# Graph layers with four LSTM passes: epsilon and the mean's sign move to POOL, input and forget terms become one operation

## The chip, the cores and the metric

One Trainium2 chip, eight cores. Every core gets 16 of the 128 graphs of the batch and runs the same program; nothing is exchanged between cores. The metric is the device time of the slowest core in microseconds, as the median of several runs. TensorE is called PE below, VectorE DVE, ScalarE ACT, GpSimd POOL and the DMA queue's engine SP.

## What is computed

The input x holds 128 graphs of 128 nodes with 128 features. Four layers follow one another, each on a normalised, clipped copy of x, each added to x:

```
for layer in (gated_messages, three_part_adjacency, gcn_and_lstms, attention):
    h = maximum((x - mean(x)) / sqrt(var(x) + 1e-5), 0)     # over the features
    x = x + layer(h)

# gcn_and_lstms: two graph convolutions, then for p = 1..4
#   windows of p nodes run through LSTM p from a zero state; the last hidden
#   state replaces the last node of its window
g = x_t @ Wih.T + h @ Whh.T + bias;  i, f, gg, o = split(g, 4)
c = sigmoid(f) * c + sigmoid(i) * tanh(gg)
h = sigmoid(o) * tanh(c)
```

## The kernel before

A core's 16 graphs are four chains of four graphs (numbers 0 to 3), a tile is [128 partitions, 4 x 128] in fp32. The stages are `const` (weights and masks), `front` (the first two layers and the third norm), `gcn`, `lstm` (passes 1 and 2, by chain), `pair` (pass 3, two chains side by side), `last` (pass 4, by chain) and `att`. Each stage is a set of named steps on each engine, for example `4.3ig` in `last` on DVE: pass 4, fourth position, product of input gate and candidate.

The order of each engine's queue is written out by hand as a table, `PLAN`: every step of every chain has a number, and `program_order` sorts the steps by it. Nothing else orders the work. Every step waits, through semaphores, for the steps whose results it reads, and an engine takes its steps strictly in the order of the table. So a step that isn't ready holds all that stands behind it on its engine. PE's queue interleaves the four chains so that one chain's products run while DVE and ACT work on another's cell.

A norm takes five steps for four graphs: `st` (statistics, DVE, four instructions), `ag` (mean and variance, DVE, four), `ve` (DVE, two: minus the mean, variance plus epsilon), `rs` (POOL, power of minus one half), `nb` (POOL, minus mean times that). ACT's `h` then scales, shifts and clips, one instruction for each graph. There are four norms for every chain; the very first is split in two halves for chain 0 (`fst`, `fag`, `fve`, `frs`, `fnb`), which arrives first.

An LSTM position takes four ACT activations `i`, `g`, `f`, `o` out of PSUM, then on DVE `ig` = (ti + 1) * tg, `fc` = (tf + 1) * c, `c` = fc / 2 + ig, then ACT's `tc` = tanh(c / 2), DVE's `h` = (to + 1) * tc, and PE's recurrent products for the next position (line 1103). A sigmoid is taken as a tanh of half the argument, which is why one is added. Position 0 has no forget term. The cell of pass 1 is 512 wide, of pass 2 256, of pass 3 336 (a pair), of pass 4 128.

PE's first real work is in `front`: bias products `outb` and `inb` (line 1021) that read `identr` and `ebL`, then the transposes `hT` (line 983). 21 products on a constant tile (line 991) run ahead of these. `ebL` is made by DVE on line 630.

Of the kernel before, what the change touches and what calls it, by code (L numbers as in the profile page):

```python
# [23 lines left out]
ALU = mybir.AluOpType  # L24
# [21 lines left out]
def lstm_names(stage):  # L46
# [4 lines left out]
    for p, s in LSTM_STEPS[stage]:  # L51
# [11 lines left out]
        dve += ([at + "ig", at + "fc"] if s else []) + [at + "c", at + "h"]  # L63
        if last and stage == "lstm":
# [9 lines left out]
        "act": ["fh0", "semH", "Wg0H", "W1H", "W2H"],  # L74
        "dve": ["warm", "fst", "fag", "identr", "out0", "half", "in0", "out1", "fve", "in1", "a_out", "ebH", "ebL",
                "colsum", "rsL", "a_in", "biasH", "biasL", "gb", "W4H", "bgH", "bgL", "w2", "w2r", "W3H", "gbIF",
                "gbO", "w2b", "maskr", "w1", "w1r"],
        "pool": ["zero", "ident", "ones", "frs", "fnb", "sem1", "dg", "sem0", "semL", "Wg0L", "W1L", "W4L", "W2L",
                 "W3L"],
# [42 lines left out]
        "lstm": {
# [5 lines left out]
        },  # L128
        "pair": {
# [3 lines left out]
        },  # L133
        "last": {
# [5 lines left out]
        },  # L140
        "att": {
# [139 lines left out]
def graph_layers_kernel(nc, x, graph, gate_cols, rows, sem_gcn_w, wih_t, whh_t, lstm_b, att_w, out):  # L281
# [4 lines left out]
    with ctx:  # L286
# [202 lines left out]
        def _(pool):  # L489
# [777 lines left out]
```

## Time and profile before

| | before |
|---|---|
| median of three runs | 161.16 us (160.3 to 161.32) |
| the profiled execution's own time | 159.68 us |
| its span on the core that is traced (core 1) | 157.9 us |
| spans of the eight cores | 156.4 to 157.9 us |
| PE busy | 146.8 us, 93% |
| DVE busy | 124.0 us, 79% |
| ACT busy | 120.6 us, 77% |
| POOL busy | 30.3 us, 19% |

The rows below come from one profiled execution. Its page and each view are of core 1, the slowest. A timeline row is start, duration, engine, line, operation, tiles; "x4" behind it means four instructions in a row, and a bracket says how long the engine stood idle ahead of it and who ended that. PE's clock was granted in full (1.00) until 150 us.

### The profile page before, as it was taken

The page shows a single profiled execution, that of the slowest core. Times are in us where ns is not written, and L with a number is a line of the kernel's source. Part 1 is how long each engine was busy: PE and PEld are TensorE (multiplying, and loading weights), DVE is VectorE, ACT ScalarE, POOL GpSimd, SP SyncE. Part 2 cuts the span into 40 slices and gives each one's busy share as a digit, 9 for nine tenths or more (in the row PEclk, how much of TensorE's full clock was granted, in tenths as well). Part 3 has the DMA queues.
Part 4 walks back from the last instruction along what each step waited for, and adds up shares of the span by engine and source line. Part 5 has one row for each costly group of instructions (what it writes and reads, how often), then busy time and mean ns, then how long its engine had stood idle before and what let it go on. Part 6 is the DMA issues. An engine that isn't in the chain of part 4 may idle for free.

```text
span 157.5 us, 2879 instructions; the slowest of 8 cores (156.4 to 157.9 us)
## 1 busy us (share of the span) xinstructions
PE 146.8 (93%) x929; PEld 122.6 (78%) x929; DVE 124.0 (79%) x431; ACT 120.6 (77%) x321; POOL 30.3 (19%) x54
## 2 busy tenths in 40 slices
PE   6989989699999999999999999899999998989991
PEld 2455556598899998889899988689899998756681
DVE  2594999879957172886998698987697999898994
ACT  3068789996795829988997676845979999989980
POOL 1193155032653008300000000000000032133000
PEclk9999999999999999999999999999999999999999
DMA  3688910000000000000000000000000000000125
GB/s 79 171 195 188 305 52 6 0 0 0 0 6 0 0 0 6 0 0 0 4 0 0 0 2 0 4 0 2 0 0 4 0 0 4 0 0 2 33 77 158
DMA packets 7183, 5.12 MB, mean 32 GB/s; under 512 B 768, under 2 KB 6144, under 8 KB 7168
## 3 DMA queue, kind: packets, MB, share of 16 engines
q1 hardware_dynamic: 7168, 4.94, 11.8%
q8 instruction: 7, 0.11, 0.3%
q14 instruction: 8, 0.07, 0.2%
HBM read 3.89 MB, written 1.05 MB: 31 GB/s over the span
## 4 chain that ended last, share of the span: by engine, by line
PE 59%; ACT 14%; DVE 13%; DMA 5%; POOL 3%; SPq 2%; issue 2%; DVEq 0%; POOLq 0%; ACTq 0%
PE bank L1103 14%; PE bank L1089 7%; PE bank L1097 7%; PE bank L1091 7%; DMA xin<-in_x 5%; ACT h L846 4%; PE bank L1056 3%; ACT z L907 3%; PE bank L1064 2%; PE bank L1083 2%; PE bank L1078 2%; POOL rs L494 2%; PE bank L1045 2%; DVE xin L833 2%; DVE st L565 2%
## 5 line engine op out<-in xcount | busy, mean ns | idle before, releaser
L907 ACT ACTIVATE z<-bank,gb 128x128 f32<-128x128 f32 (+3 forms) x102 | 42.2, 459 | 8.2 <-PE bank L1103 5.1
L1103 PE MATMUL bank<-e,WhhT 128*128 128x128 f32 (+2 forms) x160 | 29.5, 331 | 0.1
L494 POOL TENSOR_TENSOR rs<-ve,half 128x4 f32<-128x4 f32 (+1 forms) x17 | 17.2, 1011 | 53.4 <-DVE ve L576 46.0
L1103 PEld LDWEIGHTS bank<-e,WhhT 128*128 128x128 f32 x160 | 23.3, 191 | 3.8 <-DVE e L774 0.3
L1089 PE MATMUL bank<-hH,WihH 128*128 128x256 f32 (+2 forms) x72 | 22.1, 324 | 0.2 <-ACT z L907 0.2
L846 ACT ACTIVATE h<-x,nb,rs 128x128 f32<-128x128 f32 x48 | 20.0, 486 | 2.7 <-POOL nb L498 2.7
L1091 PE MATMUL bank<-hH,WihL 128*128 128x256 f32 (+2 forms) x72 | 20.5, 299 | 0.0
L1097 PE MATMUL bank<-hL,WihH 128*128 128x256 f32 (+2 forms) x72 | 17.0, 300 | 0.0
L1089 PEld LDWEIGHTS bank<-hH,WihH 128*128 128x128 f32 x72 | 13.6, 189 | 1.1 <-ACT z L907 0.6
L1091 PEld LDWEIGHTS bank<-hH,WihL 128*128 128x128 f32 x72 | 13.6, 189 | 0.5
L846 ACT ACTIVATE h<-xin,nb,rs 128x128 f32<-128x128 f32 x16 | 6.7, 483 | 7.2 <-POOL nb L498 7.1
L1097 PEld LDWEIGHTS bank<-hL,WihH 128*128 128x128 f32 x72 | 11.6, 189 | 0.5
L553 POOL MEMSET wh<- 128x4 f32 x4 | 0.4, 104 | 58.5 <-DVE e L757 58.5
L1056 PEld LDWEIGHTS bank<-mats,z 128*128 128x128 f32 x96 | 11.3, 192 | 0.2
L1056 PE MATMUL bank<-mats,z 128*128 128x128 f32 x96 | 11.4, 275 | 0.0
L565 DVE BATCH_NORM_STATS2 st<-x 128x6 f32<-128x128 f32 x48 | 10.4, 279 | 0.2
L774 DVE SCALAR_TENSOR_TENSOR e<-z,tc 128x128 f32<-128x128 f32 (+2 forms) x20 | 7.1, 357 | 3.0 <-ACT tc L934 1.4
L774 DVE SCALAR_TENSOR_TENSOR u<-z,tc 128x512 f32<-128x512 f32 (+3 forms) x14 | 7.2, 519 | 2.3 <-ACT tc L915 1.9
L907 ACT ACTIVATE e<-bank,gb 128x128 f32<-128x128 f32 (+2 forms) x20 | 8.4, 427 | 0.7 <-PE bank L1103 0.6
L749 DVE SCALAR_TENSOR_TENSOR wh<-z 128x128 f32<-128x128 f32 (+2 forms) x20 | 7.2, 358 | 2.2 <-ACT z L907 2.1
L749 DVE SCALAR_TENSOR_TENSOR e<-z 128x512 f32<-128x512 f32 (+3 forms) x14 | 7.3, 520 | 1.4 <-ACT z L907 1.2
L891 ACT ACTIVATE z<-bank 128x384 f32<-128x384 f32 x16 | 7.5, 490 | 0.9 <-PE bank L1045 0.8
(143 smaller groups left out, 341.4 us busy)
## 6 DMA issues: line engine op xcount, KB each, us to landing
xin<-in_x SPq DMA_DIRECT2D x8, 128.0 KB, 5.8
WihT<-in_wih_t SPq DMA_DIRECT2D x1, 1024.0 KB, 11.5
out<-xin SPq DMA_DIRECT2D x8, 128.0 KB, 1.8
WhhT<-in_whh_t SPq DMA_DIRECT2D x1, 768.0 KB, 9.0
rows_bc<-in_rows SPq DMA_DIRECT2D x1, 320.0 KB, 6.3
mats<-in_sem_gcn_w SPq DMA_DIRECT2D x1, 320.0 KB, 9.6
graph_t<-in_graph SPq DMA_DIRECT2D x1, 256.0 KB, 5.2
attW<-in_att_w SPq DMA_DIRECT2D x1, 64.0 KB, 8.2
```

Source lines behind the costliest of these rows:

```text
L494: return g.tensor_tensor(rs[c][:, of], ve[c][:, 0, of], half[:, of], ALU.pow)
L565: ins = v.bn_stats(st[c][:, b, :], src[c][:, b, :])
L749: v.scalar_tensor_tensor(out=(ig_ if s else cc)[:, 0:n], in0=ti_[:, 0:n], scalar=1.0, in1=tg_[:, 0:n], op0=ALU.add, op1=ALU.mult).then_inc ...
L774: v.scalar_tensor_tensor(out=dst, in0=a, scalar=1.0, in1=b, op0=ALU.add, op1=ALU.mult).then_inc(done, 1)
L846: ins = a(dst[c][:, b, :], src[c][:, b, :], ACT.Relu, bias=nb[c][:, b:b + 1], scale=rs[c][:, b:b + 1])
L891: a(z[c][:, b, :, :], (bankA, bankB)[b % 2][c][:, 0:3 * P].rearrange("p (k n) -> p k n", k=3), ACT.Copy).then_inc(done, 1)
L907: return a(dst, src, ACT.Tanh, bias=gb[:, p - 1, which:which + 1], scale=(1.0 if which == G else 0.5) * (1.0 if p == 1 else 0.5))
L1056: ins = mm_(bankA[c][:, b * P:(b + 1) * P], z[c][:, b, k, :], semW[:, k, :], start=False, stop=k == 2, skip_group_check=True)
L1089: mm_(dst, high[:, which * P:(which + 1) * P], xH, start=which in opens, stop=False, skip_group_check=True)
L1091: ins = mm_(dst, low[:, which * P:(which + 1) * P], xH, start=False, stop=False, skip_group_check=True)
L1097: ins = mm_(dst, high[:, which * P:(which + 1) * P], xL, start=False, stop=closes, skip_group_check=True)
L1103: ins = mm_(dst, weights[:, which * P:(which + 1) * P], x_, start=False, stop=True, skip_group_check=True)
```

## The change

Three things are edited.

1. `ve` is gone from `front` and `att`. POOL does `va` (variance + epsilon) and `ng` (mean times -1) ahead of `rs`, in that order on the same engine. `rs` waits for `va`. The half norm of chain 0 that stands in `const` (`fve`) stays on DVE.
2. `ig` and `fc` become `igfc`: the gate tiles lie so that input and forget gate are neighbours (`tif`), as are candidate and old cell (`tgc`), and one instruction of double width writes both products. It waits for `f`, the later of the two gates; `ig` waited only for `g`. The cell of passes 2 to 4 now lives in `tgc`.
3. All numbers of `PLAN` are new, so the order on every engine is another.

```
             if s:
                 pe += [at + "rig", at + "rfo"]
-        dve += ([at + "ig", at + "fc"] if s else []) + [at + "c", at + "h"]
+        dve += ([at + "igfc"] if s else []) + [at + "c", at + "h"]
...
-        "dve": ["st0", "ag0", "ve0", "gz", "g", "e", "u", "x1", "st1", "ag1", "ve1", "h1L", "x2", "st2", "ag2", "ve2"],
-        "pool": ["rs0", "nb0", "rs1", "nb1", "rs2", "nb2"],
+        "dve": ["st0", "ag0", "gz", "g", "e", "u", "x1", "st1", "ag1", "h1L", "x2", "st2", "ag2"],
+        "pool": ["va0", "ng0", "rs0", "nb0", "va1", "ng1", "rs1", "nb1", "va2", "ng2", "rs2", "nb2"],
...
         "pe": {
             "const": {
-            "warm1": (1370,), "warm0": (4279,), "colsum": (8051,),
+            "warm1": (1350,), "warm0": (4259,), "colsum": (6400,),
...
+                if what == "va":
+                    pool.wait_ge(*after(stage, "dve", c, "ag" + tag))
+                    g.tensor_scalar(ve[c][:, 0, of], mv[c][:, of, 1], EPS, None, ALU.add).then_inc(done, 1)
+                if what == "ng":
+                    pool.wait_ge(*after(stage, "dve", c, "ag" + tag))
+                    g.tensor_scalar(ve[c][:, 1, of], mv[c][:, of, 0], -1.0, None, ALU.mult).then_inc(done, 1)
                 if what == "rs":
                     pool.wait_ge(*after_const("dve", "half"))
-                    pool.wait_ge(*after(stage, "dve", c, "ve" + tag))
+                    pool.wait_ge(*after(stage, "pool", c, "va" + tag))
...
-                elif what == "fc":
+                elif what == "igfc":
                     dve.wait_ge(*after(stage, "act", c, at + "f"))
-                    v.scalar_tensor_tensor(out=fc_[:, 0:n], in0=tf_[:, 0:n], scalar=1.0,
-                                           in1=cc[:, 0:n], op0=ALU.add, op1=ALU.mult).then_inc(done, 1)
+                    v.scalar_tensor_tensor(out=igfc_[:, 0:2 * n], in0=tif_[:, 0:2 * n], scalar=1.0,
+                                           in1=tgc_[:, 0:2 * n], op0=ALU.add, op1=ALU.mult).then_inc(done, 1)
```

The order at the start, on DVE, from the first work on the graph's tile to the sums of its columns. The number behind a name is the chain's. Before:

```order
L627 CAST ebH<-graph_t 128x256
L565 BN_STATS st_1<-xin_1 128x6 x4
L630 TENSOR_TENSOR ebL<-graph_t,ebH 128x256
L570 BN_AGGR mv_1<-st_1 128x2 x4
L575 TENSOR_SCALAR ve_1<-mv_1 128x4
L576 TENSOR_SCALAR ve_1<-mv_1 128x4
L636 MEMSET share_r 128x128
```

The same place of the changed kernel:

```order
L634 CAST ebH<-graph_t 128x256
L624 TENSOR_SCALAR scr_in<-graph_t 128x128
L624 TENSOR_SCALAR scr_out<-graph_t 128x128
L575 BN_STATS st_1<-xin_1 128x6 x4
L580 BN_AGGR mv_1<-st_1 128x2 x4
L640 CAST identr<-ident 128x128
L637 TENSOR_TENSOR ebL<-graph_t,ebH 128x256
L643 MEMSET share_r 128x128
```

`ebL` has moved behind the four aggregates of chain 1 and the cast of the identity, which stood much earlier; the statistics of chain 1, which wait for their input, stand ahead of `ebL` in both.

The order near the end, on ACT, around the last tanh of a cell (line 945, in the changed kernel 954). `h` is the normed copy of x (line 846, now 854), `z` from a bank is a copied transpose (961, now 970), `wh` the attention's product (964, now 973). Before:

```order
L907 ACTIVATE z_0<-bank1,gb 128x128
L961 ACTIVATE z_2<-bank4 128x256
L945 ACTIVATE tc_0<-e2_0 128x128
L961 ACTIVATE z_2<-bank5 128x256
L964 ACTIVATE wh_2<-bank4 128x2x129
L846 ACTIVATE h_3<-x1_3,nb_3,rs_3 128x128 x4
L961 ACTIVATE z_3<-bank6 128x256
L969 ACTIVATE z_1<-z_1,nm_1 128x128 x2
```

The changed kernel:

```order
L915 ACTIVATE z_2<-bank5,gb 128x128
L954 ACTIVATE tc_2<-z_2 128x128
L970 ACTIVATE z_1<-bank2 128x256
L970 ACTIVATE z_1<-bank3 128x256
L854 ACTIVATE h_3<-x1_3,nb_3,rs_3 128x128 x4
L970 ACTIVATE z_3<-bank6 128x256
L973 ACTIVATE wh_1<-bank2 128x2x129
L973 ACTIVATE wh_1<-bank3 128x2x129
L970 ACTIVATE z_3<-bank7 128x256
L973 ACTIVATE wh_3<-bank6 128x2x129
L854 ACTIVATE h_0<-x1_0,nb_0,rs_0 128x128 x2
```

Before, chain 0 finished its LSTMs last, with chains 1 and 2 well into the attention. Now chain 2 is last, close behind chain 0, and the attention of chain 1 has only begun.

## Rows read from the trace of the kernel before

**Rows 1.** The page's busy times: busy us, share, instructions of each engine.

```profile
PE 146.8 (93%) x929; PEld 122.6 (78%) x929; DVE 124.0 (79%) x431; ACT 120.6 (77%) x321; POOL 30.3 (19%) x54
```

**Rows 2.** Windows by stage: length, then busy us of each engine, clock, DMA.

```profile
10.29:20.00 9.71, 9.71 (x48) 6.41 (x48) 7.25 (x42) 6.95 (x19) 3.51 (x6) 1.00 0.78 221
20.00:50.00 30.00, 27.90 (x177) 23.32 (x177) 26.45 (x122) 24.97 (x64) 11.30 (x16) 1.00 0.03 11
50.00:90.00 40.00, 40.00 (x272) 37.04 (x271) 27.72 (x63) 31.89 (x68) 6.12 (x7) 1.00 0.00 1
...
112.00:135.00 23.00, 22.21 (x191) 21.74 (x190) 20.57 (x79) 21.01 (x76) 2.83 (x7) 1.00 0.01 1
135.00:150.00 15.00, 13.79 (x85) 9.97 (x84) 13.45 (x47) 14.28 (x47) 2.86 (x5) 1.00 0.03 9
```

**Rows 3.** PE's waits: line, who released it, total us, times, longest.

```profile
PE bank L983 <- ACT h L846: 1.3, 2, 0.7
PE bank L1045 <- ACT z L891: 1.2, 1, 1.2
```

**Rows 4.** Timeline of DVE and PE around PE's first real product.

```profile
6.00 0.22 DVE L633 CAST identr<-ident 128x128 fp32r<-128x128 f32 x1
...
9.35 0.49 DVE L565 BATCH_NORM_STATS2 st<-xin 128x6 f32<-128x128 f32 x2 [0.89 <-DMA xin<-in_x]
...
9.76 0.48 DVE L630 TENSOR_TENSOR ebL<-graph_t,ebH 128x256 fp32r<-128x256 f32 x1
10.15 0.36 DVE L570 BATCH_NORM_AGGREGATE mv<-st 128x2 f32<-128x6 f32 x4
10.29 0.49 PE L1021 MATMUL bank<-ebH,identr 128*128 128x512 f32 x1 [1.18 <-DVE ebL L630]
```

**Rows 5.** DVE by line and shape: total busy us, mean ns of one, idle.

```profile
L753 DVE SCALAR_TENSOR_TENSOR wh<-e 128x128 f32<-128x128 f32 x12 | 3.4, 284 | 0.0
L815 DVE SCALAR_TENSOR_TENSOR z<-z 128x512 f32<-128x512 f32 x4 | 2.8, 692 | 0.1
L576 DVE TENSOR_SCALAR ve<-mv 128x4 f32<-128x4 f32 x15 | 2.4, 162 | 0.0
L753 DVE SCALAR_TENSOR_TENSOR wh<-e 128x256 f32<-128x256 f32 x4 | 1.7, 422 | 0.1
```

**Rows 6.** Timeline of DVE and POOL, the second norm of chain 0.

```profile
21.41 0.37 DVE L570 BATCH_NORM_AGGREGATE mv<-st 128x2 f32<-128x6 f32 x4
...
22.94 0.16 DVE L576 TENSOR_SCALAR ve<-mv 128x4 f32<-128x4 f32 x1
...
23.24 1.01 POOL L494 TENSOR_TENSOR rs<-ve,half 128x4 f32<-128x4 f32 x1 [1.30 <-DVE ve L576]
...
24.15 0.69 DVE L721 SCALAR_TENSOR_TENSOR x<-u,xin 128x512 f32<-128x512 f32 x1
...
24.32 0.58 POOL L498 TENSOR_TENSOR nb<-ve,rs 128x4 f32<-128x4 f32 x1
```

**Rows 7.** Timeline of POOL: its short instructions with nothing beside them.

```profile
9.50 0.45 POOL L528 TENSOR_TENSOR a_sem<-graph_t,ident 128x128 f32<-128x128 f32 x1
...
130.14 0.10 POOL L553 MEMSET wh<- 128x4 f32 x1
130.27 0.20 POOL L498 TENSOR_TENSOR nb<-ve,rs 128x4 f32<-128x4 f32 x1
```

**Rows 8.** Timeline of DVE and PE, a cell of pass 3 and its products.

```profile
97.20 0.51 DVE L774 SCALAR_TENSOR_TENSOR e<-z,tc 128x336 f32<-128x336 f32 x1 [0.21 <-ACT tc L934]
...
97.76 1.11 PE L1103 MATMUL bank<-e,WhhT 128*128 128x336 f32 x3
```

**Rows 9.** Timeline of ACT from the last cell's tanh to its last instruction.

```profile
138.74 0.31 ACT L945 ACTIVATE tc<-e 128x128 f32<-128x128 f32 x1
...
140.22 1.65 ACT L846 ACTIVATE h<-x,nb,rs 128x128 f32<-128x128 f32 x4 [0.20 <-POOL nb L498]
...
142.62 0.36 ACT L964 ACTIVATE wh<-bank 128x258 f32<-128x258 f32 x1
142.93 0.38 ACT L961 ACTIVATE z<-bank 128x256 f32<-128x256 f32 x1
...
153.56 0.38 ACT L973 ACTIVATE z<-bank 128x256 f32<-128x256 f32 x1 [0.28 <-PE bank L983]
```

More of the change, by code:

```diff
@@ L73 @@
         "pe": ["warm1", "warm0", "colsum"],
[L74 to L79, printed above, removed]
+        "act": ["fh0", "semH", "W2H", "Wg0H", "W1H"],
+        "dve": ["half", "warm", "fst", "fag", "fve", "ebH", "in0", "out0", "identr", "ebL", "colsum", "rsL", "in1",
+                "a_in", "out1", "a_out", "biasH", "biasL", "gb", "gbO", "W4H", "w2", "gbIF", "W3H", "w2r", "bgH",
+                "bgL", "w1", "w1r", "w2b", "maskr"],
+        "pool": ["zero", "ident", "frs", "ones", "fnb", "sem0", "sem1", "dg", "semL", "W2L", "W3L", "W1L", "Wg0L",
+                 "W4L"],
     },
@@ L372, in graph_layers_kernel @@
         ti, tg, to = ([t[:, k * COLS:(k + 1) * COLS] for t in z_flat] for k in range(3))
-        tc, c2 = per_chain("tc", [COLS]), flat_of(e2)
-        ig, fc = ([t[:, k * COLS // 2:(k + 1) * COLS // 2] for t in u2] for k in range(2))
-        tf, hs = ([t[:, k * COLS // 2:(k + 1) * COLS // 2] for t in flat_of(e1)] for k in range(2))
+        tc, c1 = per_chain("tc", [COLS]), flat_of(e2)
+        tif, tgc, igfc = ti, tg, u2
+        hs = [t[:, COLS // 2:COLS] for t in flat_of(e1)]
         y0, y1 = ([t[:, :].rearrange("p (b n) -> p b n", b=GB) for t in tiles] for tiles in (tg, tc))
@@ L398, in flat_phases @@
             return t[:, lo:hi, :, :].rearrange("p j b w -> p (j b w)")
-        ti2, tg2, to2, tc2, c22 = ti[0::2], tg[0::2], to[0::2], tc[0::2], c2[0::2]
-        ig2, fc2 = u2[0::2], u2[1::2]
-        tf2, hs2 = flat_of(e1)[0::2], flat_of(e1)[1::2]
+        n2 = 2 * GB * (P // 3)
+        tif2, tgc2 = ([t[:, 0:2 * n2] for t in z_flat[k::2]] for k in range(2))
+        igfc2 = [t[:, 2 * n2:4 * n2] for t in z_flat[1::2]]
+        to2, tc2, hs2 = to[0::2], tc[0::2], flat_of(e1)[1::2]
         x3, ah = x1, h
@@ L590, in norm_stats @@
                     aggregates(c, graphs).then_inc(done, 1)
-                if what == "ve":
-                    dve.wait_ge(*after(stage, "dve", c, "ag" + tag))
-                    mean_and_var(c, graphs).then_inc(done, 1)
             def const(step, c, done):
@@ L686, in front @@
                 what, tag = step[:2], step[2:]
-                if what in ("st", "ag", "ve"):
+                if what in ("st", "ag"):
                     if what == "st" and tag != "0":
@@ L777, in lstm @@
             def lstm(step, c, done):
-                tiles = [t[c] for t in (ti, tg, tf, to, tc, c2, ig, fc, hs, H)]
+                tiles = [t[c] for t in (tif, tgc, igfc, to, tc, c1, hs, H)]
                 lstm_cell("lstm", step, c, tiles, done)
             def pair(step, k, done):
-                tiles = [t[k] for t in (ti2, tg2, tf2, to2, tc2, c22, ig2, fc2, hs2, H2)]
+                tiles = [t[k] for t in (tif2, tgc2, igfc2, to2, tc2, (None,) * 2, hs2, H2)]
                 lstm_cell("pair", step, k, tiles, done)
@@ L793, in last @@
                 else:
-                    tiles = [t[c] for t in (ti, tg, tf, to, tc, c2, ig, fc, hs, H)]
+                    tiles = [t[c] for t in (tif, tgc, igfc, to, tc, c1, hs, H)]
                     lstm_cell("last", step, c, tiles, done)
@@ L914, in lstm @@
                     act.wait_ge(*after("lstm", "dve", c, at + "c"))
-                    a(tc[c][:, 0:n], c2[c][:, 0:n], ACT.Tanh, scale=0.5).then_inc(done, 1)
+                    a(tc[c][:, 0:n], c1[c][:, 0:n] if p == 1 else tgc[c][:, n:2 * n], ACT.Tanh, scale=0.5
+                      ).then_inc(done, 1)
                     return
-                which, dst = {"i": (I, ti), "g": (G, tg), "f": (F, tf), "o": (O, to)}[what]
+                which, dst = {"i": (I, ti[c]), "g": (G, tg[c]), "f": (F, tif[c][:, n:]), "o": (O, to[c])}[what]
                 if p == 1:
@@ L926, in lstm @@
                     act.wait_ge(*after_const("dve", "gbIF", "gbO"))
-                gate(dst[c][:, 0:n], src, p, which).then_inc(done, 1)
+                gate(dst[:, 0:n], src, p, which).then_inc(done, 1)
             def pair(step, k, done):
@@ L944, in last @@
                     act.wait_ge(*after("last", "dve", c, at + "c"))
-                    a(tc[c][:, 0:n], c2[c][:, 0:n], ACT.Tanh, scale=0.5).then_inc(done, 1)
+                    a(tc[c][:, 0:n], tgc[c][:, n:2 * n], ACT.Tanh, scale=0.5).then_inc(done, 1)
                     return
-                which, dst = {"i": (I, ti), "g": (G, tg), "f": (F, tf), "o": (O, to)}[what]
+                which, dst = {"i": (I, ti[c]), "g": (G, tg[c]), "f": (F, tif[c][:, n:]), "o": (O, to[c])}[what]
                 at_0 = (COLS // 2 if which in (G, O) else 0) + s % 2 * n
```

82 lines of the change are left out of this document (42 added, 40 removed), and 165 rows, old and new, of tables (PLAN, STEPS).

## The prediction, made before the changed kernel was run

> **What bounds the kernel now.** I read the page first: PE is at work for 146.8 us of about 158, far more than DVE, ACT or POOL [rows 1]. A share over the whole span hides where PE waits, so the windows by stage came next [rows 2]. From its first real product at 10.29 us [rows 4] to 20 us and from 50 to 90 us PE doesn't pause at all. From 20 to 50 us it stands idle for 30.00 - 27.90 = 2.1 us, from 112 to 135 us for 0.8 us. From 135 us on nothing is clearly the bound: ACT is at work for 14.28 of 15 us, PE for 13.79, DVE for 13.45. The list of waits names the pauses between 20 and 50 us: PE waits for a normed h from ACT (0.7 us the longest), and once 1.2 us for ACT to copy z out of a bank [rows 3]. So there are three places where a change can act: when PE starts, the 2.1 us of pauses up to 50 us, and the tail that ACT sets. Work taken off DVE or put on POOL between these places lies beside a full PE.
>
> **Part 1, the start: +0.6 us.** DVE holds PE back here. The statistics of chain 1 wait for their input and end at 9.35 + 0.49 = 9.84 us, `ebL` ends at 9.76 + 0.48 = 10.24 us, PE starts at 10.29 us [rows 4]. In the new order the four aggregates (0.36 us) and the cast `identr` (0.22 us) stand between the statistics and `ebL`. The statistics' input comes no sooner, so 9.84 + 0.36 + 0.22 + 0.48 = 10.90 us and PE starts at about 10.95 us, 0.66 later; a little overlap of neighbours on DVE makes it 0.6. The moved `half` and `fve` make chain 0's first h earlier, but PE can't use it before `ebL`. What hides the delay if anything does is the later pauses: up to 20 us PE is full [rows 2], so it is carried whole to there. Bounds 0 to 0.66.
>
> **Part 2, pauses up to 50 us: -0.4 us.** The steps `ve` leave DVE's queue. Their price there was not their length but their place: for the second norm of chain 0 the aggregates end at 21.41 + 0.37 = 21.78, `ve` only at 22.94 + 0.16 = 23.10, and `rs` starts at 23.24, 1.46 us after the aggregates [rows 6]. On POOL nothing stands in the way, but two more instructions do. No row shows this operation on POOL. From below I bound it by the memset of the same four columns, 0.13 us from its start to the next start, from above by the 128 wide product, 0.45 us [rows 7]. Four columns are near the memset, and `nb`, also four columns, takes 0.20, so I take 0.17 each. With 0.14 us from DVE to POOL, as 23.10 to 23.24 shows [rows 6], `rs` then starts about 0.5 us after the aggregates, this norm 0.96 us earlier. Where `ve` had followed the aggregates at once, little is gained or lost: 0.16 us and a little for the first of the two against 0.34. The two named pauses are together 0.7 + 1.2 = 1.9 us [rows 3]. One of them is a wait for ACT that was busy with another chain's h, which an earlier norm moves but doesn't shorten. I give back 0.4 of 1.9 and keep 0 and 1.9 as bounds.
>
> **Part 3, DVE's own work: 0.** Twenty cells (12 of width 128, 4 of 256, 4 of 336) merge two instructions. At 128 wide, 2 x 284 ns become 422 ns, a saving of 146 ns; at 256 wide, 2 x 422 become 692 ns, 152 ns [rows 5]; at 336 I take the same 150. Together 20 x 0.15 = 3.0 us. The 15 full pairs `ve` are 15 x 162 ns = 2.4 us, the second of a pair lying over the first [rows 5]. DVE loses 5.4 of 124 us. Between 50 and 90 us DVE is busy for 27.72 of 40 us and PE for all 40 [rows 2]: PE hides it, and it is worth nothing there. If that cover were gone it would be worth its share, which is the first rival. POOL gets at most 30 x 0.45 = 14 us more on top of 30.3 and stays far from full.
>
> **Part 4, the tail: +0.2 us.** After the last tanh of a cell at 138.74 us ACT needs until 153.56 + 0.38 = 153.94 us, 15.2 us [rows 9]. In the new order more attention work stands behind that tanh: by count 12 of the 16 h instructions instead of 8, 8 copied transposes instead of 5, 8 `wh` instead of 6. At 1.65 / 4 = 0.41 us for an h and 0.3 us for the others, as 142.62 to 142.93 shows [rows 9], that is 4 x 0.41 + 5 x 0.3 = 3.1 us more. In exchange the last tanh comes earlier. If ACT sets the pace ahead of it, by those same 3.1 us; if PE does, by the PE work that went behind the last recurrent product, by count 12 transposes and `wh` products of about 0.11 us, 1.3 us. ACT's 14.28 of 15 us [rows 2] speaks for the first, its 21.01 of 23 against PE's 22.21 for the second. Some 0.7 us of small idle pieces in the 15.2 us, such as 0.20 and 0.28 [rows 9], can be filled. So the tail is worth between 1.8 - 0 = +1.8 and 0 - 0.7 = -0.7 us. I take +0.2, nearer to the ACT end.
>
> **A rule against the change.** In the row of `nb` at 24.32 us it takes 0.58 us and ends at 24.90; the DVE instruction beside it reads two tiles and ends at 24.15 + 0.69 = 24.84 [rows 6]. With nothing beside it `nb` takes 0.20 us [rows 7]. So POOL was held for 0.38 us until DVE was through. The Trainium skill, SBUF — State Buffer, section "Who interferes with whom", says that a DVE instruction with two SBUF inputs and a GpSimd instruction that reads SBUF exclude each other for the whole of the one that began. By that rule the trace agrees, and both edits make it worse: twice as many POOL instructions that read, and DVE instructions twice as long. With this rule at full price the sum would be that of the second rival below, without it the +0.4 us of this sum.
>
> **Sum.** +0.6 - 0.4 + 0 + 0.2 = +0.4 us. The profiled execution has a time of 159.68 us around its span of 157.9 and lies 1.5 us under the median of 161.16; its sum is 160.1, and against the median it is 161.5 us.
>
> **Rivals.**
> - *Faster: the relief counts.* Between 20 and 50 us DVE is busy for 26.45 of 30 us and from 112 to 135 for 20.57 of 23 [rows 2], near enough to full for queueing to be what delays each chain. Then the pauses of 1.9 us close and the tail takes its lower bound: +0.6 - 1.9 - 0.7 = -2.0 us, 159.2 us. Against it: the pauses name ACT, not DVE.
> - *Slower: POOL is held by DVE.* Each norm now has two more reading instructions, each open to a hold of 0.3 to 0.4 us as shown. The four norms of a chain lie one behind another: 4 x 2 x 0.3 = 2.4 us if no cover is left, 161.5 + 2.4 = 163.9 us. It decides as soon as a norm's `va` and `ng` cost more than the queueing they replace, about 0.5 us each. For it: the rows above. Against it: 50 to 112 us has no norm that PE waits for.
> - *Slower: the wide cell is late.* In pass 3 only two pairs alternate. The cell's h ends at 97.71 us and its products start at 97.76 [rows 8], with no slack. `igfc` starts only after `f` and is longer than `fc` was, by about 692 - 422 = 270 ns for 256 columns [rows 5], so about 0.35 us for 336. Four cells: +1.4 us, 162.9 us.
>
> **Chances and range.** Forecast 0.55, with a range of its own of 160.3 to 162.6 us; the relief 0.22; POOL held 0.15; the wide cell 0.08. The range of 8 in 10 reaches from the relief's 159.0 us to 163.3 us, short of the full price of the held POOL. Faster or slower is counted from 1%, which is about what a measurement of this kernel can tell from no change: under 159.5 and over 162.8 us. The relief gives 0.21 for faster, the two slower rivals 0.2 for slower, 0.59 is left for the same.
>
> **What would show it.** PE's first product on line 1030 at 10.9 us or later shows part 1 right; at 10.3 wrong. The time from the aggregates to `rs` near 0.5 us in all norms shows part 2 right; 0.8 or more means that POOL is held. PE's idle time from 20 to 50 us should be about 1.7 us; under 0.5 speaks for the relief. PE's busy time should stay within 1 us of 146.8, and from 50 to 90 us there should be no pause. In pass 3 a pause ahead of the recurrent products shows the wide cell. From the last tanh to ACT's end I expect 17.5 to 18 us, with that tanh near 136.5. The forecast is wrong if PE pauses at a place that has none now.

## The result, and the profile after

| | before | after |
|---|---|---|
| median, same chip, 12 runs each | 160.28 us (159.66 to 163.67) | 161.32 us (160.21 to 176.6) |
| ratio after / before, 95% interval | | 1.0064 [1.0032, 1.0095] |
| spans of the eight cores in the profile | 156.4 to 157.9 us | 157.5 to 160.1 us |

The changed kernel takes 161.3 us, where 161.5 us was predicted. It is about 1.0 us or 0.6% slower than the kernel before beside it (0.3 to 1.0%), where the prediction's sum was +0.4 us. In some executions of either kernel a core or a die runs at a lower clock, up to the 176.6 us above; the ratios leave these out.

The busy times of the page after, of core 2, the slowest, answer to [rows 1]. The second row is the granted clock in 40 slices of 4 us.

```profile
PE 148.4 (93%) x929; PEld 125.4 (78%) x929; DVE 117.9 (74%) x379; ACT 120.7 (75%) x321; POOL 38.4 (24%) x86
...
PEclk9999999559999999999999999999999999999997
```

DVE gave up 6.1 us of work, POOL got 8.1 us, and nothing of that shows in the total. The two 5s are new and have a section of their own below. They fall on core 2, so the two kernels are compared stage by stage on core 5, whose clock is full in both. These are the windows of core 5 before, by stage, with the columns of [rows 2]:

```profile
20.00:50.00 30.00, 27.91 (x177) 23.59 (x178) 26.44 (x118) 25.20 (x64) 11.76 (x17) 1.00 0.03 10
...
90.00:112.00 22.00, 21.34 (x113) 17.69 (x112) 17.96 (x36) 14.82 (x35) 0.00 (x0) 1.00 0.01 1
```

And core 5 after:

```profile
20.00:50.00 30.00, 27.14 (x174) 23.11 (x174) 22.95 (x101) 25.19 (x64) 18.97 (x33) 1.00 0.02 5
...
90.00:112.00 22.00, 22.00 (x118) 18.13 (x117) 16.13 (x28) 15.35 (x36) 0.00 (x0) 1.00 0.00 1
112.00:135.00 23.00, 21.61 (x186) 21.13 (x184) 19.13 (x63) 20.11 (x74) 1.97 (x6) 1.00 0.01 2
```

From 20 to 50 us PE's idle time grew from 2.1 to 2.9 us, though DVE is busy for 3.5 us less there. From 50 to 90 us PE is busy for 40.00 of 40 us in both. From 90 to 112 us its idle time fell from 0.66 us to nothing. From 112 to 135 us it is 1.4 us, where it was 0.8.

PE's waits on core 5 after, in the columns of [rows 3] (the largest outside the products on the constant tile and line 1112's recurrent products, which wait 1.1 us in all):

```profile
PE bank L1054 <- issue: 1.3, 1, 1.3
...
PE bank L1030 <- DVE ebL L637: 0.7, 1, 0.7
```

The start answers to [rows 4]. Core 5 before, and then core 5 after:

```profile
6.86 0.23 DVE L617 TENSOR_SCALAR scr_out<-graph_t 128x128 f32<-128x128 f32 x1 [0.52 <-DMA graph_t<-in_graph]
...
8.10 0.86 DVE L565 BATCH_NORM_STATS2 st<-xin 128x6 f32<-128x128 f32 x4
```

```profile
6.98 0.31 DVE L634 CAST ebH<-graph_t 128x256 fp32r<-128x256 f32 x1 [1.15 <-DMA graph_t<-in_graph]
...
7.52 0.88 DVE L575 BATCH_NORM_STATS2 st<-xin 128x6 f32<-128x128 f32 x4
8.44 0.38 DVE L580 BATCH_NORM_AGGREGATE mv<-st 128x2 f32<-128x6 f32 x4
8.73 0.20 DVE L640 CAST identr<-ident 128x128 fp32r<-128x128 f32 x1
8.84 0.42 DVE L637 TENSOR_TENSOR ebL<-graph_t,ebH 128x256 fp32r<-128x256 f32 x1
9.32 0.50 PE L1030 MATMUL bank<-ebH,identr 128*128 128x512 f32 x1 [0.70 <-DVE ebL L637]
```

The last statistics instruction of chain 1 starts at 8.12 us, so PE starts 1.20 us after it. Before, on the same core, it was 8.69 and 9.34 us, 0.65. Behind these statistics the order costs 0.55 us. But on core 5 they don't wait for their input in either kernel: no bracket stands behind them. They wait for their turn on DVE, behind its work on the graph's tile, and in the new order less of that work stands ahead of them. Counted from DVE's first instruction on that tile, at 6.86 and 6.98 us, the last of them starts 1.83 us behind it before and 1.14 us after, and PE 2.48 and 2.34 us behind it. So on this core the start isn't later but 0.14 us sooner. The 0.55 us are lost in full only where chain 1's input comes late. Before, that was core 1 alone (0.89 us of waiting, [rows 4]); after, it is cores 0, 2 and 6, which wait for 1.08, 1.52 and 0.72 us.

The whole of core 5, as a ledger from PE's first real product on:

| stretch | before | after | difference |
|---|---|---|---|
| first product to last recurrent product's end | 127.03 | 125.70 | -1.33 |
| from there to the last tanh of a cell | 1.77 | 1.37 | -0.40 |
| from that tanh to ACT's end | 15.22 | 17.51 | +2.29 |
| ACT's end to the span's end | 3.93 | 4.38 | +0.45 |

The sum is +1.01 us. With the start 0.14 us sooner and the graph's tile there 0.12 us later, that is the 0.99 us by which the span grew, 157.29 to 158.28 us. Within the first row PE's pauses grew by 0.57 us (by 0.63 us up to the first recurrent product, 2.23 to 2.86; less 0.06 us after it, 1.45 to 1.39), so 1.90 us of PE's work went behind the last recurrent product.

### The profile page after: what moved, and what is told of

Read it like the earlier page. It is cut to its first block, busy times and chain, and to the rows that moved or that the text cites. A ratio compares the mean times of both kernels' runs of the same rounds, so it can differ in the third digit from the quotient of the medians.

```text
span 160.1 us, 2859 instructions; the slowest of 8 cores (157.5 to 160.1 us)
## 1 busy us (share of the span) xinstructions
PE 148.4 (93%) x929; PEld 125.4 (78%) x929; DVE 117.9 (74%) x379; ACT 120.7 (75%) x321; POOL 38.4 (24%) x86
## 4 chain that ended last, share of the span: by engine, by line
PE 69%; DVE 12%; ACT 7%; POOL 4%; DMA 3%; SPq 1%; issue 1%; DVEq 0%; POOLq 0%
PE bank L1112 15%; PE bank L1098 9%; PE bank L1106 8%; PE bank L1100 8%; PE bank L1065 7%; PE bank L1054 6%; ACT h L854 4%; DMA xin<-in_x 3%; DVE xin L841 2%; PE bank L1073 2%; PE bank L1092 2%; PE bank L1087 2%; POOL rs L497 2%; DVE st L575 2%; PE bank L1223 2%; PE bank L992 1%
## 5 line engine op out<-in xcount | busy, mean ns | idle before, releaser
L915 ACT ACTIVATE z<-bank,gb 128x128 f32<-128x128 f32 (+3 forms) x122 | 47.8, 459 | 8.0 <-PE bank L1106 4.2
L508 POOL TENSOR_SCALAR ve<-mv 128x4 f32<-128x4 f32 (+1 forms) x16 | 4.8, 297 | 30.3 <-DVE mv L580 30.0
L761 DVE SCALAR_TENSOR_TENSOR wh<-z 128x256 f32<-128x256 f32 (+1 forms) x16 | 7.8, 486 | 3.4 <-ACT z L915 3.3
L1054 PE MATMUL bank<-a_semH,hH 128*128 128x384 f32 x16 | 7.4, 462 | 1.3 <-issue 1.3
```

The lines of the kernel that those rows point to most:

```text
L761: v.scalar_tensor_tensor(out=igfc_[:, 0:2 * n], in0=tif_[:, 0:2 * n], scalar=1.0, in1=tgc_[:, 0:2 * n], op0=ALU.add, op1=ALU.mult).then_in ...
L915: return a(dst, src, ACT.Tanh, bias=gb[:, p - 1, which:which + 1], scale=(1.0 if which == G else 0.5) * (1.0 if p == 1 else 0.5))
L1054: ins = mm_(R[:, 0:3 * P], x_[c][:, b, :], w[:, :, :].rearrange("p k n -> p (k n)"), start=m == 0, stop=m == 2)
```

## Experiments

Chains, edits and order can be taken apart, because any of the three edits can be made alone: the norm's steps on POOL, the wide operation, and the numbers of `PLAN`. All versions but those named otherwise have the tiles of the changed kernel. Each time is a ratio to the kernel before on the same chip. "Pauses in front" is PE's idle time from its first real product to the first recurrent product, "pauses in the passes" that from there to the last recurrent product, both as the median of the eight cores; before they are 2.15 and 1.46 us, after 2.86 and 1.39 us.

The time is that of the slowest core, and one core's late input or low clock moves it. So a second number helps: the median of the eight cores' spans, as the mean of the executions. Its difference to the kernel before, on the same chip (one chip for runs 1 to 4, one for 5 to 8, one for 9 to 12), in us, each to within 0.2:

| run | 1 | 2 | 3 | 4 | 5 | 6 | 7 | 8 | 9 | 10 | 11 | 12 |
|---|---|---|---|---|---|---|---|---|---|---|---|---|
| median core | +1.14 | +1.68 | +2.73 | +0.91 | +0.05 | +1.47 | +0.73 | +1.29 | +4.36 | +3.42 | +2.47 | +0.41 |

**1. The norm on POOL in the old order.**

```diff
-            "ve1": (21256, 24557, 30325, 38607),          # dve, front; ve0, ve2 and att's ve3 alike
+            "va1": (21630, 24932, 30699, 38981),          # pool, front
+            "ng1": (21631, 24933, 30700, 38982),
             "rs1": (21632, 24934, 30701, 38983),
```

> The order of before, with va and ng on POOL right ahead of rs in place of ve on DVE; ig and fc stay apart (as neighbours in the new tile layout). If the change's 1.0 us comes from its new order, this is within 0.3 us of before. If POOL's two further instructions, held by DVE's two-input instructions, cost the time, this is 0.5 to 1.2 us slower than before. If DVE's queue was the limit, it is 0.5 us or more faster.

Measured: 1.0078 [1.0042, 1.0114], about 1.2 us slower. Pauses in front 2.85 us, in the passes 1.58 us. PE's longest wait on core 5, on line 1146 (line 1045 of the kernel before), was 1.2 us [rows 3] and is now:

```profile
PE bank L1146 <- ACT z L991: 1.6, 1, 1.6
```

What happened is best seen in one norm that had no queue to lose. Before, core 5, chain 2's second norm:

```profile
31.27 0.37 DVE L570 BATCH_NORM_AGGREGATE mv<-st 128x2 f32<-128x6 f32 x4
31.68 0.17 DVE L575 TENSOR_SCALAR ve<-mv 128x4 f32<-128x4 f32 x1
31.76 0.16 DVE L576 TENSOR_SCALAR ve<-mv 128x4 f32<-128x4 f32 x1
...
32.06 1.01 POOL L494 TENSOR_TENSOR rs<-ve,half 128x4 f32<-128x4 f32 x1 [4.46 <-DVE ve L576]
```

The same norm in this version:

```profile
31.54 0.37 DVE L668 BATCH_NORM_AGGREGATE mv<-st 128x2 f32<-128x6 f32 x4
...
32.00 0.23 POOL L596 TENSOR_SCALAR ve<-mv 128x4 f32<-128x4 f32 x1 [4.13 <-DVE mv L668]
32.31 0.23 POOL L599 TENSOR_SCALAR ve<-mv 128x4 f32<-128x4 f32 x1
32.51 1.04 POOL L585 TENSOR_TENSOR rs<-ve,half 128x4 f32<-128x4 f32 x1
```

From the end of the aggregates to `rs` it was 32.06 - 31.64 = 0.42 us and is 32.51 - 31.91 = 0.60 us. Over the 15 full norms of core 5, 10 took 0.42 to 0.47 us before; only five stood in a queue on DVE, with 0.74 to 1.46 us. Now nine take 0.59 to 0.63 us and none less. All ten became longer, six by 0.13 to 0.21 us and four by 0.32 to 0.52 us; in each of those four a `va` or `ng` took 0.32 to 0.58 us instead of 0.23. Of the five, three became shorter. Together the 15 are 1.7 us longer. The norm that gained most is the one of [rows 6], 1.46 to 0.60 us on core 5, and its gain arrives nowhere: chain 0's h starts at 24.45 us instead of 24.42, held by ACT.

**2. The wide operation in the old order.**

```diff
-            "4.1ig": (125808, 110855, 118064, 122315), "4.1fc": (126013, 111059, 118329, 122580),
+            "4.1igfc": (126013, 111059, 118329, 122580),     # dve; every other cell alike
```

> The order of before, with igfc at the place of fc; ve stays on DVE. If the order is the cause: within 0.3 us of before, as PE covers the longer cell. If the wide cell is late: PE pauses ahead of line 1112's products in pass 3, 0.5 to 1.4 us slower.

Measured: 1.0114 [1.0068, 1.0159], about 1.8 us slower. Pauses in front 2.13 us, unchanged; in the passes 2.21 instead of 1.46 us. The window of core 5, and in its timeline the recurrent products of pass 3 that started without a pause in [rows 8]:

```profile
90.00:112.00 22.00, 20.98 (x110) 17.09 (x109) 16.60 (x31) 14.25 (x34) 0.00 (x0) 1.00 0.01 1
```

```profile
94.20 0.86 DVE L843 SCALAR_TENSOR_TENSOR z<-z 128x672 f32<-128x672 f32 x1 [0.23 <-ACT z L997]
...
96.72 2.53 PE L1194 MATMUL bank<-e,WhhT 128*128 128x336 f32 x8 [0.42 <-DVE e L864]
```

This is the rival "the wide cell is late", at its place and with its sign. The wide form takes 0.86 us where `fc` alone took 0.51, so the cell is 0.35 us later, as the rival had it, and the pause ahead of its products grew by as much, from 0.07 to 0.42 us. Most of the rest of the 0.75 us is a second pause on core 5, ahead of pass 4 (line 1180, 0.18 to 0.52 us), where PE waits for ACT's copy of z.

**3. Both edits in the old order.** The two diffs above together.

> Both edits in the order of before. Order as the cause: within 0.4 us of before, 0.7 to 1.2 us faster than the changed kernel. Edits as the cause: 1.0 us slower than before, like the changed kernel.

Measured: 1.0178 [1.0137, 1.022], about 2.8 us slower. Pauses 2.94 us in front and 2.34 us in the passes. 0.78 + 1.14 = 1.92%: the two edits add up.

**4. The new order alone.** `ve` back on DVE behind `ag`, `igfc` split back:

```diff
+            "ve1": (19494, 23732, 29617, 33895),          # dve, one behind ag1
...
-            "4.1igfc": (121218, 110407, 124152, 118156),
+            "4.1ig": (121217, 110406, 124151, 118155), "4.1fc": (121218, 110407, 124152, 118156),
```

> The order of the changed kernel without its edits: ve on DVE right behind the aggregates, ig right ahead of fc, fc at the place of igfc. Order as the cause: at least as slow as the changed kernel, 1.0 to 1.5 us over before. Edits as the cause: equal to before.

Measured: 1.0116 [1.0074, 1.0157], slower than before. The interval overlaps that of the finished change, which has the same order, and the median core lost less, 0.91 us against the 1.47 us of run 6. Pauses 2.38 us in front and 1.32 us in the passes, and PE starts 1.48 us behind chain 1's last statistics instead of 0.65 us: here `ve` too stands ahead of `ebL`. The timeline of core 5, from the aggregates to `ebL`:

```profile
8.17 0.38 DVE L665 BATCH_NORM_AGGREGATE mv<-st 128x2 f32<-128x6 f32 x4
8.58 0.17 DVE L670 TENSOR_SCALAR ve<-mv 128x4 f32<-128x4 f32 x1
...
8.86 0.42 DVE L725 TENSOR_TENSOR ebL<-graph_t,ebH 128x256 fp32r<-128x256 f32 x1
```

So in this order the POOL edit is worth 1.48 - 1.20 = 0.28 us at the start, which it gives back by larger pauses in front (2.38 to 2.86 us).

**5. The tiles alone, in the old order.** No row of `PLAN` differs from the kernel before; only the gates' tiles lie side by side, and `ig` and `fc` write the halves of one tile.

> The order and the instructions of before, with only the new places of the gate tiles. It tells whether the places of the tiles, and not the wide instruction, cost the 1.1% of old_order_wide. If the edits' own latency is the cause: within 0.2% of before. If the tiles' places matter: 0.5 to 1% slower.

Measured: 1.002 [0.9986, 1.0054], no difference that shows. Pauses 2.12 and 1.46 us. The rises of runs 1 to 3 are those of the edits, not of the tiles below them.

**6. The changed kernel once more**, unedited, beside the next two.

> The changed kernel once more, beside its variants on one chip: 0.3 to 0.9% over before by either theory.

Measured: 1.0083 [1.0048, 1.0118], as the first time.

**7. The new order with the wide operation, the norm on DVE.** Of run 4's diff only the first line.

> The changed kernel with ve back on DVE right behind the aggregates; igfc stays. If va and ng on POOL cost about 0.7 us in the front in any order, as the pauses of old_order_pool say, this is 0.5 us (0.3%) or more faster than changed_again. If the new order hides POOL's latency or needs DVE's relief, it is no faster, and up to 0.7 us slower.

Measured: 1.0068 [1.0039, 1.0097]. Pauses 2.37 us in front and 1.39 us in the passes. Beside run 4's 2.38 and 1.32 us the wide operation costs 0.07 us of pauses here, a tenth of the 0.75 us of run 2. From here to the changed kernel the pauses in front go from 2.37 to 2.86 us: that is the norm on POOL in this order, 0.49 us. In time runs 4, 6 and 7 lie within 0.5% of one another and their intervals overlap. The median core tells them apart: 158.26 us in run 6 and 157.52 us here, on the same chip, so in this order the norm on POOL costs 0.74 us. The order alone costs 0.91 us (run 4), and the wide operation on top of it nothing that shows (0.73 against 0.91 us, on two chips).

**8. `ebL` early in the changed kernel.**

```diff
-            "identr": (8177,), "ebL": (8313,),
+            "identr": (6740,), "ebL": (7021,),
```

> The changed kernel with identr ahead of the statistics of chain 1 and ebL right behind them, as before. Prediction's part 1: the time from those statistics to PE's first product falls by 0.4 to 0.6 us and the time by as much (0.3%). If PE's later pauses swallow the start: PE starts earlier, the time stays within 0.1 us of changed_again.

Measured: 1.0103 [1.0049, 1.0158]. PE does start 0.65 us behind chain 1's last statistics, 0.55 us sooner by that count, and on core 3 the first recurrent product comes 69.01 us behind these statistics instead of 69.49 (core 5 after). The time doesn't show it, and the median core's span fell by only 0.2 us against run 6 (158.26 to 158.09 us). The reason is the yardstick: `identr` now stands ahead of the statistics and makes them later. Counted from DVE's first instruction on the graph's tile, the last of them starts 1.70 us behind it on core 3 instead of 1.14 (core 5 after), and PE at 2.35 instead of 2.34 us.

**9. Old order up to pass 3, new order behind it.** Both edits; the numbers of `last` and `att` are those of the changed kernel on every engine.

> Both edits; the order of before up to pass 3, the changed kernel's for pass 4 and the attention. If the new tail costs time of its own (more of ACT's attention work behind the last tanh, part 4 of the prediction), this is 0.5% or more slower than old_order_both's 1.8% over before. If the new tail is what saves the wide cell of pass 4, it is 0.3 to 0.8% faster than that, about 1.2% over before. From the last tanh to ACT's end: about 17.5 us.

Measured: 1.0263 [1.0206, 1.032]. Pauses in the passes 3.55 us, where run 3, with the old order throughout, has 2.34 us. From the last tanh to ACT's end 17.5 us.

**10. The reverse graft.** New order up to pass 3, and the old one in `last` and `att`.

> Both edits; the changed kernel's order up to pass 3, that of before for pass 4 and the attention. New tail costly: at or under before's time, 0.5% under the changed kernel. New tail useful: 1.0 to 1.5% over before. From the last tanh to ACT's end: about 15.3 us; that tanh at 138 us or later.

Measured: 1.0251 [1.0205, 1.0297]. Pauses in the passes 2.13 us, the last tanh at 140.86 us, from there to ACT's end 15.2 us. The two grafts show the same from both sides: the tail's length belongs to the tail's order (15.2 and 17.5 us whatever stands ahead of it), but neither half can be exchanged alone. Between 112 and 135 us PE isn't idle more than before in run 10 (it is busy for 22.45 of 23 us). That it does work there which a fitting order leaves for behind the last recurrent product is argued; no run tests it.

**11. A filled pause.** Four products on the constant tile ahead of PE's wait for `hH` of chain 0, into a bank that is overwritten right behind. This is added work; nothing is left out.

```diff
                     pe.wait_ge(*after_const("pool", "semL"))
+                    if b == 0 and c == 0:
+                        for _ in range(4):
+                            mm_(bankA[0][:, :], warm[:, 0:P], warm[:, :], start=True, stop=True)
                     pe.wait_ge(*after("front", "act", c, "h1H"))
```

> The changed kernel with four products on the constant tile (0.35 us each, written to a bank that the next product overwrites) ahead of PE's first product of the second layer, where PE stood idle for 1.3 us. If that pause is what lets the granted clock fall to a half at 28 us on some cores: no core shows it, and the time is 0.3 to 0.6% under the changed kernel. If it has another cause: 2 to 4 of 8 cores still show it, and the time is the same or 0.1 us more.

Measured: 1.0141 [1.0085, 1.0197]. The interval overlaps run 6's, but the median core is 2.47 us over the kernel before, where run 6 is 1.47 us over it, so this is slower than the changed kernel. What it says on the clock stands in the last section. The four fillers and the first real product behind them, core 5:

```profile
24.83 1.03 PE L1132 MATMUL bank<-warm 128*128 128x512 bf16 x4
...
26.22 0.44 PE L1139 MATMUL bank<-a_semH,hH 128*128 128x384 f32 x1 [0.36 <-ACT hH L965]
```

The real product is as early as in the changed kernel: 26.22 - 9.52 = 16.70 us behind PE's first real product, against 26.08 - 9.32 = 16.76. ACT ends at 153.98 us as the median of the cores, against 153.97. The loss is behind ACT. SP's eight issues of output stores, core 5 after and then in this run:

```profile
151.92 4.48 SPq L486 DMA_DIRECT2D out<-xin  x8
```

```profile
152.10 5.81 SPq L568 DMA_DIRECT2D out<-xin  x8
```

They take 1.3 us longer, and no edit touches them. It is one issue: on seven of the eight cores the fourth takes 1.34 to 1.99 us instead of 0.37, on the eighth the fifth takes 1.21 us. Why is open.

**12. The old order with an early start.** The kernel before with `ebL` ahead of chain 1's statistics, and chain 0's first half norm (`half`, `fve`, `frs`, `fnb`) as early as in the new order.

```diff
-            "fve": (6858,), ... "half": (6536,), ... "ebL": (8390,),     # dve
+            "fve": (4266,), ... "half": (749,), ... "ebL": (7412,),
-            "ones": (7712,), "frs": (8042,), "fnb": (9086,),             # pool
+            "frs": (4886,), "ones": (5854,), "fnb": (6016,),
```

> No edit, order of before, but half, fve and ebL ahead of what waits for chain 1's input, and the column sums right behind its statistics. If PE's start bounds the kernel as part 1 of the prediction has it: PE starts about 0.8 us sooner and the time is 0.5% under before. If a chain's norms bound the first 30 us instead: PE starts sooner, its pauses grow by as much, and the time is that of before.

Measured: 1.0041 [1.001, 1.0071]. PE now starts 0.45 us ahead of chain 1's last statistics, 1.1 us sooner than before by that count, and the first recurrent product comes 67.0 us behind these statistics instead of 67.5. But the edit moved the statistics too: they don't wait for their input on any core, they stand behind `ebL`. Counted from DVE's first instruction on the graph's tile, as the median of the cores, PE starts at 2.13 instead of 2.48 us, 0.35 us sooner, and chain 1's last statistics at 2.58 instead of 1.83 us, 0.75 us later. The pauses in front grow from 2.15 to 2.82 us, and the first recurrent product comes at 69.58 us, against 69.41 us before and 69.15 us in run 5, whose order is that of before. So nothing was saved up to there, and the median core is 0.41 us slower.

No version beat the kernel before.

## Why the prediction was right or wrong

The sign of the sum and the case (no change over 1%) were right. That the times agree, 161.5 and 161.3 us, owes something to the reference: the kernel before had a median of 161.16 us then and 160.28 us beside the changed one. The rise was +1.0 us where +0.4 stood. Step by step, against the profile of core 5:

| step | predicted | core 5 |
|---|---|---|
| 1, the start | +0.6 | -0.14 (+0.55 behind chain 1's statistics) |
| 2, pauses up to 50 us | -0.4 | +0.63 (and -0.06 behind them) |
| 3, DVE's own work | 0 | 0 |
| 4, the tail | +0.2 | -1.90 - 0.40 + 2.29 + 0.45 = +0.44 |

The steps sum to +0.87 us on core 5, counted from DVE's first work on the graph's tile. The time says +1.0, with an interval of +0.5 to +1.5, and the median core of run 6 +1.47 us. So the total was close because misses cancelled: +0.6 stood for a start that cost little on most cores, and -0.4 for a step that cost.

**Part 1** had the mechanism and, for most cores, the wrong size. `ebL` does stand behind the aggregates and `identr`, and PE starts 0.55 us later behind chain 1's statistics. The sum took it that these statistics wait for their input. That is so on core 1, whose rows were read; on the seven other cores before they stood in DVE's queue, and the new order lets them start sooner. Counted from DVE's first work on the graph's tile PE's start, as the median of the cores, is 2.48 us before, 2.71 us after and 2.49 us in run 6, so 0 to 0.2 us and not 0.6. The named sign, a product at 10.9 us or later, did not come either: on core 2, whose input is the latest, PE starts at 10.18 us.

**Part 2 is the step that failed.** The -0.4 us of shorter pauses came out as +0.63 us on core 5, of which run 7 puts 0.49 us down to the norm on POOL, and in the median core's span that edit costs 0.74 us (runs 6 and 7). It said that the price of `ve` was its place in DVE's queue, "not its length", and priced the two POOL instructions at 0.17 us each. The generalisation from one norm was wrong: [rows 6] is the worst of 15. Ten of the 15 had `ve` right behind the aggregates, at 0.42 to 0.47 us in all. On POOL the floor is 0.59 us, as run 1's rows show. There `va` costs 0.31 us from start to next start (32.00 to 32.31) and `ng` 0.20 us, 0.51 together where the sum had 0.34; the start behind the aggregates costs 0.09 us, less than the 0.14 us assumed. And the gain itself was a queue on DVE exchanged for one on POOL. Here is the very norm of [rows 6] after the change, core 5; its aggregates end at 20.25 + 0.38 = 20.63 us:

```profile
19.67 1.04 POOL L497 TENSOR_TENSOR rs<-ve,half 128x4 f32<-128x4 f32 x1
20.79 0.40 POOL L501 TENSOR_TENSOR nb<-ve,rs 128x4 f32<-128x4 f32 x1
21.27 0.23 POOL L508 TENSOR_SCALAR ve<-mv 128x4 f32<-128x4 f32 x1
21.58 0.23 POOL L511 TENSOR_SCALAR ve<-mv 128x4 f32<-128x4 f32 x1
21.77 1.04 POOL L497 TENSOR_TENSOR rs<-ve,half 128x4 f32<-128x4 f32 x1
22.89 0.74 POOL L501 TENSOR_TENSOR nb<-ve,rs 128x4 f32<-128x4 f32 x1
```

POOL is with chain 3's norm until 21.19 us, so `rs` starts 1.14 us behind the aggregates, not 0.5. Its `nb` ends at 23.63 us, and the path to PE's longest pause runs on from there. ACT and PE, core 5 after:

```profile
23.67 1.65 ACT L854 ACTIVATE h<-x,nb,rs 128x128 f32<-128x128 f32 x4 [0.28 <-POOL nb L501]
...
25.35 0.63 ACT L883 ACTIVATE hH<-h 128x512 fp32r<-128x512 f32 x1
...
26.08 0.41 PE L1054 MATMUL bank<-a_semH,hH 128*128 128x384 f32 x1 [1.27 <-issue]
```

"issue" is no cause: the product reads `hH`, which ends at 25.98 us. So PE's 1.27 us hang on POOL's queue. Over all 15 norms of core 5 the time from the aggregates to `rs` is 0.42 us as the median before, 0.87 us after (0.59 to 1.91), 0.60 us in the old order (run 1), and 0.42 us in the new order with `ve` on DVE (run 7). That PE's pauses in front answer to it is shown by runs 1 and 7: with the norm on POOL they are 2.85 us instead of 2.12 (run 5) in the old order, and 2.86 instead of 2.37 us in the new one. The pause ahead of line 1054 is 1.27 us, and 0.18 us in run 7.

**The rival "POOL is held by DVE"** had a real mechanism. Its price is small as a mean and large where PE waits. Chain 3's norm and what DVE does beside the two norms, core 5 after:

```profile
18.63 0.68 DVE L728 SCALAR_TENSOR_TENSOR x<-u,xin 128x512 f32<-128x512 f32 x1
18.70 0.70 POOL L508 TENSOR_SCALAR ve<-mv 128x4 f32<-128x4 f32 x1 [1.16 <-DVE mv L580]
...
20.54 1.11 DVE L715 SCALAR_TENSOR_TENSOR u<-h,gg,u 128x128 f32<-128x128 f32 x4
...
22.89 0.69 DVE L728 SCALAR_TENSOR_TENSOR x<-u,xin 128x512 f32<-128x512 f32 x1
```

`va` takes 0.70 instead of 0.23 us and ends at 19.40, just behind the DVE instruction's 19.31. The `nb` above does the same: 0.74 us beside a DVE instruction of two tiles from 22.89 to 23.58 us. The `nb` at 20.79 us takes 0.40 us beside the four of line 715. The Trainium skill, SBUF — State Buffer, section "Who interferes with whom", says that a DVE instruction with two SBUF inputs and a GpSimd instruction that reads SBUF contend, and that the second to begin waits until the first is through. The trace agrees with it: 0.70 and 0.74 us here, 0.23 and 0.20 us with nothing beside them.

On the way to PE's longest pause this is most of the loss. Chain 3's `va` and `nb` took 0.47 + 0.20 = 0.67 us more than free ones. Without that POOL would have been free at 21.19 - 0.67 = 20.52 us, ahead of the end of chain 0's aggregates at 20.63 us, and there would have been no queue: 0.55 us. Chain 0's own `nb` lost another 0.54 us. These are estimates from the rows above, 1.1 us together, where the same norm before had one hold, of 0.38 us ([rows 6]). In run 7 the time from these aggregates to the end of `nb` is 1.71 us, here 3.00. No run takes the holds away alone, so how much of the 0.74 us they are stays open.

The rows of POOL by line give the mean price over the run:

```profile
L511 POOL TENSOR_SCALAR ve<-mv 128x4 f32<-128x4 f32 x15 | 5.1, 338 | 1.2
L508 POOL TENSOR_SCALAR ve<-mv 128x4 f32<-128x4 f32 x15 | 4.5, 301 | 28.7 <-DVE mv L580 28.4
```

The means are 0.07 and 0.11 us above the free 0.23 us, 0.18 us for each norm where the rival took 2 x 0.3. Four norms of a chain make 0.7 us, not 2.4, without what `nb` loses.

**The rival "the wide cell is late"** was judged too lightly. The old order has no room for it, and the new one has. Run 2 shows it in full: 0.75 us more pauses and +1.1% in time. In the new order PE doesn't pause at all from 90 to 112 us. DVE's rows of the wide forms, core 5 after, answer to [rows 5]:

```profile
L761 DVE SCALAR_TENSOR_TENSOR wh<-z 128x256 f32<-128x256 f32 x12 | 5.1, 423 | 3.4 <-ACT z L915 3.3
L761 DVE SCALAR_TENSOR_TENSOR z<-z 128x672 f32<-128x672 f32 x4 | 3.4, 850 | 2.4 <-ACT z L915 2.4
```

They are the sizes that **part 3** took from [rows 5], and DVE's sum fell by 6.1 us (5.4 predicted), worth nothing as said. The rival "the relief counts" is out: in none of runs 1, 2, 3 and 7 did a DVE with less work shorten PE's pauses.

**Part 4** had the mechanism and the long term. ACT, core 5 after, answers to [rows 9]:

```profile
136.39 0.32 ACT L954 ACTIVATE tc<-z 128x128 f32<-128x128 f32 x1
...
153.51 0.38 ACT L982 ACTIVATE z<-bank 128x256 f32<-128x256 f32 x1 [0.25 <-PE bank L992]
```

The tanh is near 136.5, and from it to ACT's end it is 17.51 us, in the 17.5 to 18 forecast; runs 9 and 10 tie this to the order of `last` and `att`. Its gain was under-sized (1.90 us of PE's work went behind the last recurrent product, 1.3 by count), and one term was left out: the last outputs come closer together, DVE's last one ends at 155.98 instead of 155.03 us and the end follows ACT by 4.38 instead of 3.93 us.

One forecast sentence named the test that mattered: the forecast is wrong if PE pauses at a place that has none now. It does, on core 5 at 24.81 us for 1.27 us, ahead of line 1054, and at 132.74 us for 1.12 us, ahead of the recurrent products on line 1112.

## What to carry to other kernels

Before you price an instruction by its place in a queue, list all its instances: the norm with the longest queue was one of 15, and ten had no queue, so what the move did to them (0.13 to 0.52 us longer each) outweighed what it did for the five. Work moved to an idle engine lands in that engine's own queue; look who is served there at that time, since an engine that is 20% busy over the span can be full for the few microseconds in which all chains norm at once, and here another engine's work held it there besides.

Measure a start from an event that the edit can't move. Chain 1's statistics looked like the arrival of an input, because on the one core that was read they were; on the others the edits moved them by 0.6 to 0.8 us, and three versions looked slower or faster at the start than they were.

An operation merged over two inputs waits for the later of them, and an order made for the two short ones may have no room for the long one (+1.1% here with less work on DVE). An order that is written out by hand fits one set of durations: judge an edit and its order together, and don't expect halves of two orders to fit.

## What the runs showed of the hardware

**PE's clock fell in the new order's front, and hardly ever in the old one's.** Core 1 after, windows of 2 us around it, with the granted clock as the third figure from the end:

```profile
24.00:26.00 2.00, 0.73 (x3) 0.03 (x1) 0.93 (x9) 2.00 (x7) 0.08 (x1) 1.00 0.00 0
...
28.00:30.00 2.00, 2.00 (x10) 2.00 (x10) 1.96 (x8) 2.00 (x7) 1.31 (x2) 0.55 0.00 0
30.00:32.00 2.00, 2.00 (x7) 1.29 (x5) 2.00 (x13) 2.00 (x7) 0.06 (x1) 0.60 0.02 4
```

PE had paused for most of 24 to 26 us, and was then busy without a break when the clock fell from 2.4 to 1.2 GHz; from 32 us on it was 1.00 again. Cores 0 and 1 had one such stretch of 3.4 us, core 2 one of 6.8 us. The same product at either level, core 2 and then core 3:

```profile
31.04 0.52 PE L1054 MATMUL bank<-a_semH,hH 128*128 128x384 f32 x1
```

```profile
28.18 0.34 PE L1054 MATMUL bank<-a_semH,hH 128*128 128x384 f32 x1
```

On core 2 the first recurrent product comes 69.35 us behind the first real product, on core 5 68.29 us: the long stretch cost 1.06 us. Core 2 is the slowest core, at 160.1 us where the median of cores 4 to 7 is 158.3; its first product also came late, at 10.18 us instead of 9.32. On core 1, with the short stretch, it is 68.40 us: 0.1 us, because the pauses that follow became shorter (2.29 instead of 2.86 us).

The profiles show such a fall between 5 and 140 us on no core before, nor in runs 1, 2, 3, 4, 5, 9 and 12; on two cores in run 7, three after, two and three in runs 6 and 8, and one each in runs 10 and 11 (run 6 has a fall near 11 us on two more). Every execution has each core's mean granted clock on record, so more can be counted, in those that the ratios rest on. A core with one stretch of 3.4 us has a mean of 0.985 to 0.990, with one of 6.8 us 0.97 to 0.976. At 0.990 or below are 0 of 432 cores of the kernel before, 0 of 128 in runs 1 to 3, 5 of 208 in runs 5, 9 and 12, 4 of 48 in run 4, 13 of 88 in run 7, 46 of 160 in the changed kernel (here and in run 6), and 6 of 40 in run 11. Where in an execution the clock fell these means don't say. So the fall comes with the new order's front, and more often with the norm on POOL. The long stretch is on 20 of those 160 cores, and on none in runs 4, 7 and 11.

The five other cores after had the same pause of PE (core 5: 1.27 us at 24.81 us) and no fall, so the pause alone doesn't decide it. Run 11 cut it to 0.36 us, and the falls became rarer and none was long. That points at the pause, but it was another chip, and five executions are few. What separates the cores that fall from those that don't is open.

In 9 of the 10 executions behind the 161.3 us the slowest core was one with the long stretch, and the tenth was the fastest, 160.21 us; in run 6 it was 5 of 10. Still the rise in time doesn't need it: in run 6 the slowest core's span grew by 1.35 us on average and the median core's by 1.47 us.

**A series of DMA issues can stretch with no edit near it.** The eight issues of output stores on SP took 4.48 us in one kernel and 5.81 us in another that is the same from 27 us on, one of them 1.94 us instead of 0.37, and the span's end moved with them. Its cause was not tried.
